# A graph network's collecting pass: one accumulator in SBUF in place of two

### What does this kernel compute?

```python
x = _layernorm(x + _L0_gnn_ref(x, edge_attr_16, W_node, W_edge, attn_vec, edge_index))
x = _layernorm(x + _L1_gnn_ref(x, edge_attr_128, edge_index_t))

def _L1_gnn_ref(r, e, a):                      # a[:, 0] = src, a[:, 1] = dst
    rij = r[a[:, 0]] * e
    rji = r[a[:, 1]] * e
    out = jax.ops.segment_sum(rij, a[:, 1], num_segments=r.shape[0])
    out = out + jax.ops.segment_sum(rji, a[:, 0], num_segments=r.shape[0])
    return out
```

### What does the change do?

There is one accumulator, `acc1`. The destination's addition of a tile waits for the source's addition of the tile before it, and the source's addition waits for the destination's just ahead of it. The clearing of `acc2` and the seven merging additions of the last norm are gone, and so is the buffer.

```diff
--- before.py
+++ after.py
@@ -1394,10 +1394,8 @@
                 link = Chain(dve, chain)
                 link.n = m.norm_links
                 v.memset(eps[:, :], EPS_LN)
-                for lo, hi in PIECES:
-                    link(v.tensor_tensor(y[:, lo:hi, :], y[:, lo:hi, :], m.acc2[:, lo:hi, :], ALU.add))
-                    for b in range(lo, hi):
-                        last = v.bn_stats(stats[:, b, :], y[:, b, :])
+                for b in range(BLOCKS):
+                    last = v.bn_stats(stats[:, b, :], y[:, b, :])
                 link(last)
                 spread_of(v, link, stats, sums, gaps, shift, var).then_inc(var_ready, 1)
                 dve.wait_ge(dev_ready, 2)
@@ -1794,8 +1792,7 @@
             def _(dve):
                 v = nc.vector
                 v.tensor_copy(iota_bank, iota)
-                v.tensor_copy(m.acc1[:, :, :], m.x1)
-                v.memset(m.acc2[:, :, :], 0.0).then_inc(idx_ready, 1)
+                v.tensor_copy(m.acc1[:, :, :], m.x1).then_inc(idx_ready, 1)
                 dve.wait_ge(idx_ready, 1)
 
                 def source_lanes(g):
@@ -1826,11 +1823,13 @@
                     dve.wait_ge(tot_d, n + 1)
                     dve.wait_ge(tot_s, n + 1)
                     for u in range(QUAD):
-                        for acc, b, part, done in ((m.acc1, into[u], bank[n % 3], added_d), (m.acc2, intoS[u], bank[3 + n % 3], added_s)):
-                            if n or u:
-                                dve.wait_ge(done, QUAD * n + u)
-                            a = acc[:, bass.ds(b, 1), :].rearrange("p b f -> p (b f)")
-                            v.tensor_tensor(a, a, part[:, u * P:(u + 1) * P], ALU.add).then_inc(done, 1)
+                        if n or u:
+                            dve.wait_ge(added_s, QUAD * n + u)
+                        a = m.acc1[:, bass.ds(into[u], 1), :].rearrange("p b f -> p (b f)")
+                        v.tensor_tensor(a, a, bank[n % 3][:, u * P:(u + 1) * P], ALU.add).then_inc(added_d, 1)
+                        dve.wait_ge(added_d, QUAD * n + u + 1)
+                        a = m.acc1[:, bass.ds(intoS[u], 1), :].rearrange("p b f -> p (b f)")
+                        v.tensor_tensor(a, a, bank[3 + n % 3][:, u * P:(u + 1) * P], ALU.add).then_inc(added_s, 1)
 
                 source_lanes(0)
                 hot(0)
@@ -1921,7 +1920,6 @@
         m.x1 = odd[:, 0:BLOCKS * FEAT].rearrange("p (b f) -> p b f", b=BLOCKS)
         phase_scatter(nc, m)
         m.acc1 = m.acc_flat[:, 0:BLOCKS * FEAT].rearrange("p (b f) -> p b f", b=BLOCKS)
-        m.acc2 = sb("acc2", [P, BLOCKS, FEAT])
         phase_collect(nc, m)
         phase_norm2(nc, m)
```

### What did one profiled run look like?

The page is one execution under the profiler, slowest core; times in us unless marked ns, Lnnn a source line. Parts: engine busy times, 40 slices in busy tenths (PEclk is TensorE's granted clock), DMA queues, the critical chain, the costliest instruction groups (busy, mean ns, idle before and its releaser), DMA issues. The chain is left out here.

```text
span 3487.1 us, 50807 instructions
## 1 busy us (share of the span) xinstructions
PE 1851.6 (53%) x9969; PEld 1711.1 (49%) x9969; DVE 1953.6 (56%) x4919; ACT 1019.4 (29%) x2893; POOL 2432.5 (70%) x2511
## 2 busy tenths in 40 slices
PE   3387777777777814333333333324565555555552
PEld 3277677776777814232333332223455545555542
DVE  6867777777777583222222222216666666766666
ACT  1244445444554630000000000003333333333331
POOL 2777777767777117777777777777777777777772
PEclk8566766767776756665665666656777777776786
DMA  4333333333333148565665556656655665566553
GB/s 117 63 77 71 74 67 72 69 66 69 69 70 61 22 98 202 159 179 156 161 171 158 160 169 161 150 112 175 169 154 155 165 168 155 155 170 165 154 140 84
DMA packets 693465, 436.94 MB, mean 125 GB/s; under 512 B 187156, under 2 KB 651310, under 8 KB 693166
## 3 DMA queue, kind: packets, MB, share of 16 engines
q1 hardware_dynamic: 610578, 258.30, 31.6%
q0 software_dynamic: 79872, 173.96, 18.5%
q10 hardware_dynamic: 2716, 1.37, 0.1%
HBM read 355.41 MB, written 77.99 MB: 124 GB/s over the span
## 5 line engine op out<-in xcount | busy, mean ns | idle before, releaser
L1548 POOL DMA_INDIRECT rows_by_src<-cross,idx_s x784 | 750.8, 958 | 293.3 <-issue 285.7
L798 POOL DMA_INDIRECT ring<-h_rows,src_idx x784 | 755.9, 964 | 270.2 <-issue 235.5
L1775 POOL DMA_INDIRECT got_rows<-x_rows,src_idx x784 | 765.6, 976 | 244.5 <-issue 234.3
L1686 PE MATMUL bank<-acc_odd,OT_s 128*128 x1664 | 360.7, 392 | 698.1 <-DVE OT_s L1656 546.4
L1686 PEld LDWEIGHTS bank<-acc_odd,OT_s 128*128 128x128 f32 x1664 | 322.2, 275 | 737.1 <-issue 724.4
L1868 PE MATMUL bank<-got_rows,O_c 128*128 128x128 f32 x1664 | 343.6, 371 | 499.9 <-DVE got_rows L1843 478.0
L1833 DVE TENSOR_TENSOR acc<-acc,bank 128x128 f32 x1664 | 464.3, 288 | 178.6 <-issue 115.8
L1868 PEld LDWEIGHTS bank<-got_rows,O_c 128*128 128x128 f32 x1664 | 298.7, 269 | 540.5 <-DVE got_rows L1843 473.6
L1661 DVE TENSOR_TENSOR cross<-ea_s,bank 128x512 f32<-128x512 f32 x208 | 143.1, 688 | 721.0 <-DMA rows_by_src<-cross,idx_s 649.9
L1787 ACT ACTIVATE OS_c<-const,nrel_c 128x128 f32<-128x128 f32 x832 | 263.3, 387 | 709.8 <-DVE nrel_c L1806 709.8
L1234 PE MATMUL bank<-ring,O_b 128*128 128x136 f32 x1664 | 346.2, 367 | 91.5 <-DVE ring L1127 82.1
(11 more groups left out here) (279 smaller groups left out, 2225.5 us busy)
## 6 DMA issues: line engine op xcount, KB each, us to landing
srow<-rows_by_src SPq DMA_DIRECT2D x98, 576.0 KB
dstR<-in_dst SPq DMA_DIRECT2D x98, 512.0 KB, 9.3
ea_s<-in_ea SPq DMA_DIRECT2D x98, 512.0 KB, 12.0
ea_c<-in_ea SPq DMA_DIRECT2D x98, 512.0 KB
ring<-h_rows,src_idx POOLq DMA_INDIRECT x784
rows_by_src<-cross,idx_s POOLq DMA_INDIRECT x784, 3.2
got_rows<-x_rows,src_idx POOLq DMA_INDIRECT x784
ef<-in_ea SPq DMA_DIRECT2D x49, 128.0 KB
```

The costliest lines, as they stand in the source:

```text
L798: nc.gpsimd.indirect_dma_start(ring[:, x % RING, s, :], None, m.H, bass.IndirectOffsetOnAxis(ap=at, axis=0)).then_inc(rows_in[x % RING], 16)
L1548: p.indirect_dma_start(m.S, bass.IndirectOffsetOnAxis(ap=at, axis=0), cross[:, k, s, :], None).then_inc(put[k][q], 16)
L1686: last = nc.tensor.matmul(bank[q][:, u * P:(u + 1) * P], OT[:, k, QUAD * q + u, :], m.x1[:, bass.ds(blocks[u], 1), :].rearrange("p b f -> ...
L1775: nc.gpsimd.indirect_dma_start(got_rows[:, k, s, :], None, m.X1, bass.IndirectOffsetOnAxis(ap=at, axis=0)).then_inc(got[k][q], 16)
```

### How long did it take before?

| | us |
|---|---|
| median of 3 runs | 3486.67 (3486.22 to 3487.81) |
| profiled execution, own time | 3488.87 |
| profiled execution, span | 3487.1 |
| GpSimd busy over the span | 2432.5 (70%) |
| VectorE busy over the span | 1953.6 (56%) |
| TensorE matmul busy over the span | 1851.6 (53%) |
| ScalarE busy over the span | 1019.4 (29%) |

### Faster or slower?

The kernel now needs 5.7% more time.

| | before | after |
|---|---|---|
| median of 6 runs, us | 3486.78 | 3680.97 (3676.03 to 3694.19) |
| ratio, 95% interval | | 1.0566 (1.0546 to 1.0585) |
| profiled execution, span, us | 3487.1 | 3674.3 |
| first to last addition start of the collecting pass, us | 2385.5 to 3450.4 | 2372.9 to 3645.4 |
| GpSimd busy, us | 2432.5 | 2423.7 |

A forecast was written before the change was run, and what follows sets the result against it. GpSimd's gathers bound the kernel before, VectorE after the change. The time before, 3487 us, plus 193 for the longer pass, less 7 for merging, made 3673 us, with a range of 3580 to 3720.

The forecast's parts named there:

- GpSimd's gathers set the pace before, at 5.12 us a quad, and VectorE had slack: Collecting pass before the change: four gathers of 1.28 us make 5.12 us a quad; VectorE needs about 4.1 without added waiting.
- The wait holds back the address arithmetic too, 0.29 us from the end of an addition to the next: VectorE's queue: register operations also wait, so about 0.29 us pass between dependent additions, putting them about 0.58 us apart.
- The check beside it: Spacing of VectorE's additions before the change: 0.29 + 0.29 = 0.59 us, taken as two spacings of 0.295 us.
- Eight additions take 4.3 us, 1.9 more: VectorE's additions in one quad: 0.58 us apart, 0.5 for the first pair, so 4.3 us instead of 2.35.
- VectorE becomes the bound at 6.0 to 6.1 us a quad: Collecting pass after the change: VectorE's 4.1 + 1.9 us a quad exceeds GpSimd's 5.12.
- The share of 4.1 us for VectorE's old work: VectorE's quad before: 3.67 us plus a quarter of the 2.29 us compare is 4.24, about 4.1 with work prepared ahead.
- 193 in the forecast: Growth of the collecting pass: 208 quads of 6.05 us are 1258 us, against 1065 at 5.12, so +193 us.
- No merging, 7.5 us saved; no clearing, worth little: Merging additions at the end save 7.5 us; the 5.3 us clearing lay ahead of the first gathered rows, worth little.

### Why was the prediction right?

The forecast was 3673 us, in a range of 3580 to 3720; 3681 us were measured. The main cause of the loss: every addition now waits for the one just ahead of it, and that wait stands ahead of the register operations that work out the addition's address, so the address arithmetic no longer overlaps with an addition. Additions went from 0.295 to 0.58 us apart, and VectorE's work for a quad of edge tiles grew by 1.94 us, past the 5.12 us that GpSimd's gathers need for one. With the chain and the single accumulator kept and only the wait moved from the register operation to the addition itself, the additions stood 0.323 us apart and the kernel took 3474.9 us, 206 less than the changed kernel and 12 less than the kernel before.

- **GpSimd's gathers set the pace before, at 5.12 us a quad, and VectorE had slack.** Right. The pass took 1064.9 us for 208 quads, 5.12 us each, and VectorE's multiplication waited 141.8 us for gathered rows.
- **The wait holds back the address arithmetic too, 0.29 us from the end of an addition to the next.** Right, and the step on which all the rest hung. In the trace before, the register operation for the third addition of a quad ran at 3448.6, when the addition that it waited for, two places back, ended, and not at 3448.5, when the queue was free. The trace after has the gap of 0.29 us in row upon row, and moving the wait took it away. The check beside it, that an addition and such a gap of 0.29 us make two of the old spacings of 0.295 us, was in part luck, since later additions of that quad were not held by their waits. The lines of the kernel before, 3448.8 to 3449.0 us:

```profile
L1833 DVE TENSOR_TENSOR acc<-acc,bank x2: 289/289/289, 3448.5 to 3448.9; 128x128 f32 x2
...
L1833 DVEq ALU_OP  x1: 45/45/45, 3448.9 to 3448.9; - x1
```

The addition two places back had ended at 3448.8 (3448.5 and 0.289), but the queue turned to the next address only at 3448.9, 0.04 us after the addition just ahead had started.

- **Eight additions take 4.3 us, 1.9 more.** Right: from 3006.23 to 3010.52, and the quad grew by 1.94 us.
- **VectorE becomes the bound at 6.0 to 6.1 us a quad.** Right: 1272.5 / 208 = 6.12 us. GpSimd now waits 216.5 us for buffers where it had waited 4.6. The share of 4.1 us for VectorE's old work leaned on work that the queue does ahead during the one-hot compare, the 2.29 us in which VectorE makes the one-hot matrices of four quads; the trace has it, as an addition starts 0.60 us after the multiplication behind a compare (2999.97 to 3000.57) and 1.46 us after it in the next quad (3004.77 to 3006.23). The pass took 207.6 us longer, against 193 in the forecast, which is 0.07 us a quad. The forecast had no term for the 34 late additions, which start 0.85 to 0.95 us after the one ahead; they add 12 of these 15 us. What makes them late is open.
- **No merging, 7.5 us saved; no clearing, worth little.** Right. The stretch from the end of the pass to the sums of the statistics is 7.9 us shorter (9.6 us for 17.5). From the copy into the accumulator to the first addition it was 19.4 us with the 5.3 us clearing (2366.04 to 2385.48) and 19.4 without it (2353.5 to 2372.9): without it VectorE waited 6.2 us for the rows stored by source, which its next instruction reads.
- **The sum of the two traces.** 207.6 for the pass, less 7.9 for merging, less 12.5 because the passes ahead of it, which the change doesn't touch, ended sooner in this execution (the copy starts at 2353.5 instead of 2366.0), make 187.2 us: the spans differ by 187.2. In the other three kernels profiled, with the same passes ahead, the copy starts between 2359.8 and 2361.3, so I take those 12.5 us for a spread between executions and no gain. The medians differ by 194.2 us, where the forecast had 186. That the forecast came within 8 us is in part luck: the pass alone was 15 us over its term, and part of that was offset by such a spread.

The single buffer costs nothing by itself. With two accumulators, merging and clearing all kept, and only the waits drawn to the neighbour, the kernel took 3689.0 us, and its additions too stood 0.58 us apart. VectorE's slack is real, but smaller than the sum had it. With the neighbour's wait in every second quad only, the loss was 33 us, far from half of the 202 us that it costs in all quads, yet not zero: a quad took 5.30 us where 4.1 and half of 1.9 make 5.05. VectorE also waits for TensorE there (55.3 us in 900), in 51 waits that are each 0.4 us longer than the usual idle time of 0.69 us; that makes some 0.12 us a quad, an estimate, and it was not in the 4.1 us. The other half of the missing 0.25 us is open. In the changed kernel this plays no part: its waits, 2450 to 3600 us, have no row of an addition waiting for TensorE.

The Trainium skill, in "Perfetto Trace Analysis", section "DVE / Act Engine Instruction (TENSOR_ADD, Activation, etc)", says that an instruction first goes into a wait queue, that the sequencer is then free to decode the next, and that the profiler's end of an instruction is when its write has been acknowledged. The kernel with the wait on the addition fits the last point: the next start is about 0.035 us behind that end. It shows the second one in part. Address arithmetic did run while an addition was at work, but not while one was still waiting: the operations for the addition at 3003.63 ended by 3003.55, those for the following one began in the tenth of a microsecond in which it started, and the queue ran none of this address arithmetic from 3003.55 to 3003.63. The Trainium skill, in "VectorE: DVE Perf Modes", section "The DRAIN you can't avoid", has eight copies take the same time with a semaphore after each as with one at the end, the semaphore costing nothing extra. Here, against the spacing of 0.295 us before, waiting for the addition just ahead costs 0.03 us where the wait stands on the addition, and 0.29 us where it stands ahead of the address arithmetic; so for instructions with run-time addresses the measurement decides.

### What carries over to other kernels?

A dependence between short instructions with run-time addresses costs more than the dependence: if its wait is written ahead of the address, the register operations fall between every two of them (0.29 us beside an addition of 0.29 us). Look in the trace at what the engine's queue does after the releasing instruction has ended; if there is address arithmetic, put the wait on the instruction itself, and a second accumulator that only served to hide the gap can go, as it could here (3474.9 us with one, 3487.05 with two). Before pricing such a gap, find the slack of that engine against the pace setter for one turn of the loop, its waits for other engines included: up to the slack the gap costs little (33 us here in half of the quads), and what goes beyond it is paid in every turn (202 us in all of them).

### What did the runs show of the hardware?

- A wait written ahead of an instruction with a run-time address takes effect on the first register operation: the queue's two ALU operations (45 ns each) and the fused one (57 ns) run only after the release, and the addition starts 0.29 us after it. Their busy times make 0.15 us; the rest lies between them. Where a single ALU operation (40 ns) and a fused one (64 ns) stand there, as between the first two additions of the quad shown after the change, it is 0.22 us:

```profile
L1832 DVEq ALU_OP  x1: 40/40/40, 3006.6 to 3006.6; - x1
L1832 DVEq FUSED_REGOPS  x1: 64/64/64, 3006.6 to 3006.6; - x1
L1832 DVE TENSOR_TENSOR acc<-acc,bank x1: 288/288/288, 3006.7 to 3006.7; 128x128 f32 x1
```

- The same wait on the addition lets the queue work out the address while the addition ahead still runs, and the dependent addition starts about 0.035 us after the end of the one ahead, 0.323 us from start to start. Before the change, when an addition waited for the last but one, two additions were 0.295 us apart, so in that form the dependence on the neighbour costs 0.03 us.
